# Where the row sums stand, how image 0 is read, and how the last chunk leaves: one change to a gated grid GCN kernel

## The edit

The row sums of image t+1 are taken just ahead of the mix that uses them, instead of those of image t+2 after it. The left add of the top third is issued in three pieces (12, 3 and 16 rows) instead of two (15 and 16). Image 0 is loaded in halves of thirds, after a first piece of four rows, and its adds are made by these halves; three more columns of statistics hold the second halves' sums. The shift of image 1 and the bias of image 0 are mixed later. The last image's second chunk is taken before x is added into its last third, and its last chunk is taken by single banks, each stored by SyncE. Counts of semaphores and columns that follow from this are left out here.

```diff
+    FIRST = 4 * W
...
+    EXTRA = 3
+    SECOND = -EXTRA
...
+        def wait_first_half(engine, j):
+            if j == 0:
+                engine.wait_ge(first_rows_in, 16)
+            engine.wait_ge(first_half_in[j], 16)
...
+        def sums(t):
+            return stat(t, -extra(t), extra(t) + SUMS)
...
 # SyncE
-            FIRST = TPIX // 2
             sp.dma_start(x_third(0, 0, 0, FIRST), x_dram[0, :, 0:FIRST]).then_inc(first_rows_in, 16)
-            sp.dma_start(x_third(0, 0, FIRST, TPIX - FIRST), x_dram[0, :, FIRST:TPIX]).then_inc(x_in[0][0], 16)
-            load(0, 1)
-            load(0, 2)
+            sp.dma_start(x_third(0, 0, FIRST, HPIX - FIRST), x_dram[0, :, FIRST:HPIX]).then_inc(first_half_in[0], 16)
+            sp.dma_start(x_third(0, 0, HPIX, HPIX), x_dram[0, :, HPIX:TPIX]).then_inc(x_in[0][0], 16)
+            for j in range(1, THIRDS):
+                at = j * TPIX
+                sp.dma_start(x_third(0, j, 0, HPIX), x_dram[0, :, at:at + HPIX]).then_inc(first_half_in[j], 16)
+                sp.dma_start(x_third(0, j, HPIX, HPIX), x_dram[0, :, at + HPIX:at + TPIX]).then_inc(x_in[0][j], 16)
...
+            for b in range(BANKS):
+                sp.wait_ge(last_banks_taken, b + 1)
+                at = PIX - CPIX + b * BANK
+                sp.dma_start(out_dram[LAST, :, at:at + BANK], x_third(LAST, 0, at, BANK)).then_inc(last_banks_stored, 16)
...
 # ScalarE
             guess_rstd(0)
-            take_shift(1)
             seed(0, 0)
             take_hidden(0)
             exp_gate(0)
             act.wait_ge(params_in, 16)
             scale_weights(0)
+            take_shift(1)
             square(1, 0)
...
-                    store(t, 2, PER_THIRD)
+                    store_last(6)
+                    store_last(7)
...
 # VectorE
+            def add_first(j, half):
...
+                at = W if (j, half) == (0, 0) else half * HPIX
+                n = (half + 1) * HPIX - at
+                here, up, left = x_third(0, j, at, n), x_third(0, j, at - W, n), x_third(0, j, at - 1, n)
+                nc.vector.scalar_tensor_tensor(out=s_third(0, j, at, n), in0=up if j == 2 else here, scalar=1.0,
+                                               in1=left if j == 2 else up, op0=ALU.mult, op1=ALU.add,
+                                               accum_out=stat(0, SECOND + j if half else T0 + j)).then_inc(
+                                                   rest_summed if j else first_summed, 1)
...
+            def take_last_bank(b):
+                q = CHUNKS - 1
+                dve.wait_ge(last_banks_mixed, b + 1)
+                cells = slice(b * BANK, (b + 1) * BANK)
+                x = x_chunk(LAST, q)[:, cells]
+                nc.vector.scalar_tensor_tensor(out=x, in0=ps_chunk(q)[:, cells], scalar=of(bias, LAST), in1=x,
+                                               op0=ALU.add, op1=ALU.add).then_inc(last_banks_taken, 1)
...
-            TOP_ROWS = TROWS // 2
+            MIDDLE, END = 13, TROWS // 2
             def start_top(t):
-                add_left(t, 0, 1, TOP_ROWS - 1)
+                add_left(t, 0, 1, MIDDLE - 1)
+            def middle_top(t):
+                add_left(t, 0, MIDDLE, END - MIDDLE)
             def end_top(t):
-                add_left(t, 0, TOP_ROWS, TROWS - TOP_ROWS)
+                add_left(t, 0, END, TROWS - END)
             sum_first_row(0)
-            add_up(0, 0)
-            add_up(0, 1)
-            add_up_and_left(0)
+            for j in range(THIRDS):
+                add_first(j, 0)
+                add_first(j, 1)
             sum_last_row(0)
             start_top(0)
             take_var(0)
-            sum_first_row(1)
             take_dev(0)
             refine_rstd(0)
+            sum_first_row(1)
+            middle_top(0)
             end_top(0)
...
                 add_left(t, 1, 0, TROWS)
                 take(t, 1)
-                if t == 0:
-                    sum_rows(1)
                 add_up(t + 1, 1)
                 add_up_and_left(t + 1)
+                sum_rows(t + 1)
                 take(t, 4)
                 start_top(t + 1)
                 take_var(t + 1)
-                if t + 2 < IMAGES:
-                    sum_rows(t + 2)
+                middle_top(t + 1)
                 take_dev(t + 1)
                 refine_rstd(t + 1)
                 end_top(t + 1)
...
             add_left(LAST, 1, 0, TROWS)
+            take(LAST, 1)
             add_x_in_last()
-            for q in range(CHUNKS):
+            for q in range(2, CHUNKS - 1):
                 if kind(LAST, q) == ADDED:
                     take(LAST, q)
+            for b in range(BANKS):
+                take_last_bank(b)
...
 # TensorE
             mix_stats(0)
-            mix_shift(1)
             pe.wait_ge(params_in, 16)
             mix_hidden(0)
             mix_gate(0)
-            mix_bias(0)
+            mix_shift(1)
             for t in range(IMAGES):
                 after = {}
+                if t == 0:
+                    after[0, 1, 1] = lambda: mix_bias(0)
```

More of the change, by code:

```diff
@@ L57, in gated_grid_gcn, with extra @@
     STATS = EPS_COLUMN + 1
+    EXTRA = 3
+    SECOND = -EXTRA
+    def extra(t):
+        return EXTRA if t == 0 else 0
     def order(t):
@@ L86, in gated_grid_gcn @@
         mean_mix = sb("mean_mix", [CH, CH])
-        stats = sb("stats", [CH, IMAGES * STATS])
-        means_junk = sb("means_junk", [CH, SUMS])
-        dev_junk = sb("dev_junk", [CH, SUMS])
+        stats = sb("stats", [CH, EXTRA + IMAGES * STATS])
+        means_junk = sb("means_junk", [CH, EXTRA + SUMS])
+        dev_junk = sb("dev_junk", [CH, EXTRA + SUMS])
         squares_junk = sb("squares_junk", [CH, HALVES + 1])
@@ L119, in gated_grid_gcn @@
         first_rows_in = sem("first_rows_in")
+        first_half_in = [sem(f"first_half_in{j}") for j in range(THIRDS)]
         x_in = [[sem(f"x_in{n}_{j}") for j in range(THIRDS)] for n in range(SLOTS)]
@@ L158, in gated_grid_gcn @@
         dve_took = sem("dve_took")
+        last_banks_mixed = sem("last_banks_mixed")
+        last_banks_taken = sem("last_banks_taken")
+        last_banks_stored = sem("last_banks_stored")
         def x_third(t, j, first, n):
@@ L166, in x_rows @@
             return x_third(t, 0, row * W, n * W).rearrange("p (r w) -> p r w", w=W)
+        def wait_first_half(engine, j):
+            if j == 0:
+                engine.wait_ge(first_rows_in, 16)
+            engine.wait_ge(first_half_in[j], 16)
         def wait_x(engine, t, j):
+            if t == 0:
+                wait_first_half(engine, j)
             engine.wait_ge(x_in[t % SLOTS][j], 16 * (t // SLOTS + 1))
@@ L200, in stat @@
         def stat(t, n, count=1):
-            return stats[:, t * STATS + n:t * STATS + n + count]
+            at = EXTRA + t * STATS + n
+            return stats[:, at:at + count]
+        def sums(t):
+            return stat(t, -extra(t), extra(t) + SUMS)
         def mixed(t, n):
@@ L237, in square @@
             def square(t, h):
-                if t == 0 and h == 0:
-                    act.wait_ge(first_rows_in, 16)
+                if t == 0 and h % 2 == 0:
+                    wait_first_half(act, h // 2)
                 else:
-                    wait_x(act, t, h * THIRDS // HALVES)
+                    wait_x(act, t, h // 2)
                 if h == 0:
@@ L252, in take_moments @@
                     act.wait_ge(moments_ready, t)
-                nc.scalar.activation(means_junk[:, :], ps_mean[:, 0:SUMS], ACT.Identity,
+                n = extra(t) + SUMS
+                nc.scalar.activation(means_junk[:, 0:n], ps_mean[:, 0:n], ACT.Identity,
                                      accum_out=of(moments, t)).then_inc(moments_ready, 1)
@@ L298, in take, with store, store_last @@
                 nc.scalar.activation(x_chunk(t, q), ps_chunk(q), ACT.Identity, bias=of(bias, t)).then_inc(act_took, 1)
[L300 to L309, removed]
+            def store(t, j):
+                for q in third_at(t, j):
+                    wait_taken(act, t, q)
+                if t:
+                    act.wait_ge(out_stored[j], 16 * t)
+                at = j * TPIX
+                act.dma_start(out_dram[t, :, at:at + TPIX], x_third(t, 0, at, TPIX)).then_inc(out_stored[j], 16)
+            def store_last(q):
+                wait_taken(act, LAST, q)
+                if q == 6:
+                    act.wait_ge(out_stored[2], 16 * LAST)
+                act.dma_start(out_dram[LAST, :, q * CPIX:(q + 1) * CPIX], x_chunk(LAST, q)).then_inc(out_stored[2], 16)
             act.dma_start(mean_mix[:, :], mean_mix_dram).then_inc(mean_mix_in, 16)
@@ L365, in _ @@
                     take(t, 6)
-                    store(t, 2, PER_THIRD)
+                    store_last(6)
+                    store_last(7)
             act.wait_ge(out_stored[0], 16 * IMAGES)
             act.wait_ge(out_stored[1], 16 * IMAGES)
-            act.wait_ge(out_stored[2], 16 * (LAST + PER_THIRD))
```

(52 more changed lines are left out.)

## The program it belongs to

```python
def _gn(v, G=32, eps=1e-5):
    B_, C_, H_, W_ = v.shape
    g = v.reshape(B_, G, C_ // G, H_, W_)
    m = jnp.mean(g, axis=(2, 3, 4), keepdims=True)
    s = jnp.var(g, axis=(2, 3, 4), keepdims=True)
    return ((g - m) / jnp.sqrt(s + eps)).reshape(v.shape)

def _L0_conv_ref(x, w_fc1, w_fc2, gcn_w, gcn_b):          # x: (32, 128, 96, 96) float32
    y = x.mean(axis=(2, 3))
    y = sigmoid(relu(y @ w_fc1.T) @ w_fc2.T)
    xg = x * y[:, :, None, None]
    src, dst = _grid_edges(h, w)                          # from above, from the left, and from itself
    deg = segment_sum(ones, dst); dinv = rsqrt(deg)
    norm = dinv[src] * dinv[dst]
    xw = xf @ gcn_w                                       # xf: xg as (b, h*w, c)
    out = segment_sum(xw[:, src, :] * norm[None, :, None], dst) + gcn_b
    return out                                            # back as (b, c, h, w)

x = x + _L0_conv_ref(_gn(x), w_fc1, w_fc2, gcn_w, gcn_b)
```

## The kernel as it stood

| | |
|---|---|
| time, median of 3 | 740.45 us (739.31 to 742.12) |
| profiled execution | 741.38 us, its span 739.5 us |
| granted clock of TensorE, mean | 0.987 |
| busy: TensorE, VectorE, ScalarE, GpSimd | 705.4, 699.3, 658.2, 417.0 us (95, 95, 89, 56%) |
| chain that ended last | TensorE 54%, DMA 37%, ScalarE 3%, VectorE 2%, issue 2% |
| DMA | 302.84 MB, 410 GB/s on average; 427 GB/s from 49 to 350 us |

### Its profile

The page is one execution under the profiler, slowest core; times in us unless marked ns, Lnnn a source line. Parts: engine busy times, 40 slices in busy tenths (PEclk is TensorE's granted clock), DMA queues, the critical chain, the costliest instruction groups (busy, mean ns, idle before and its releaser), DMA issues.

```text
span 739.5 us, 7857 instructions
## 1 busy us (share of the span) xinstructions
PE 705.4 (95%) x1788; PEld 315.6 (43%) x1788; DVE 699.3 (95%) x748; ACT 658.2 (89%) x1022; POOL 417.0 (56%) x549
## 2 busy tenths in 40 slices
PE   2899999999999999999999999999998999999995
PEld 0444444444444444444444444444444444444442
DVE  5899999999999999999999999999999999999994
ACT  6799999999999998999999889899898998999971
POOL 2617765456765555665545665446654556654570
PEclk8699999999999999999999999999999999999999
DMA  9999999999999999999999999999999999999657
GB/s 371 427 413 430 429 428 429 427 431 429 429 429 427 424 429 421 431 425 423 420 417 427 430 412 415 422 422 426 429 400 419 413 408 430 427 423 419 258 209 303
DMA packets 28414, 302.84 MB, mean 410 GB/s; under 512 B 3152, under 2 KB 3280, under 8 KB 4048
## 3 DMA queue, kind: packets, MB, share of 16 engines
q1 hardware_dynamic: 14112, 151.26, 49.3%
q10 hardware_dynamic: 14256, 151.07, 48.1%
HBM read 151.32 MB, written 150.99 MB: 409 GB/s over the span
## 4 chain that ended last, share of the span: by engine, by line
PE 54%; DMA 37%; ACT 3%; DVE 2%; issue 2%; ACTq 0%; SPq 0%; DVEq 0%
PE ps L679 39%; DMA out<-x_slots 20%; DMA x_slots<-in_x 17%; PE ps L684 13%; ACT x_slots L298 2%; PE ps_gate L650 1%; ACT junk L246 1%; PE ps_mean L641 1%; PE ps_gate L660 0%; DVE s_ring L515 0%; PE ps_gate L655 0%; DVE s_ring L506 0%; ACT ps L293 0%; DVE x_slots L528 0%; DVE pooled L557 0%
## 5 line engine op out<-in xcount | busy, mean ns | idle before, releaser
L679 PE MATMUL ps<-s_ring,w_scaled 128*128 128x512 f32 x1152 | 545.9, 602 | 0.5 <-issue 0.4
L679 PEld LDWEIGHTS ps<-s_ring,w_scaled 128*128 128x128 f32 x1152 | 212.6, 191 | 233.4 <-issue 233.3
L246 ACT ACTIVATE junk<-x_slots,shift 128x1536 bf16<-128x1536 f32 x192 | 300.3, 1564 | 4.5 <-DMA x_slots<-in_x 1.1
L298 ACT ACTIVATE x_slots<-ps,bias 128x1024 f32<-128x1024 f32 x189 | 208.2, 1102 | 16.8 <-PE ps L679 9.8
L506 DVE TENSOR_TENSOR s_ring<-s_ring,x_slots 128x1425 f32<-128x1425 f32 (+2 forms) x96 | 215.3, 2242 | 0.0
L495 DVE SCALAR_TENSOR_TENSOR s_ring<-x_slots 128x2976 f32<-128x2976 f32 x64 | 211.3, 3301 | 2.9 <-DMA x_slots<-in_x 2.1
L684 PE MATMUL ps<-x_slots,w_plus_eye 128*128 128x512 f32 x372 | 192.5, 599 | 0.0
L433 POOL TENSOR_TENSOR s_ring<-s_ring,edge 128x64 f32<-128x64 f32 x32 | 13.4, 418 | 223.8 <-DVE s_ring L506 223.8
L528 DVE SCALAR_TENSOR_TENSOR x_slots<-ps,bias,x_slots 128x1024 f32<-128x1024 f32 x99 | 126.4, 1278 | 4.8 <-PE ps L679 4.8
L379 POOL TENSOR_TENSOR stats<-x_slots 128x1 f32<-128x1 f32 x32 | 103.3, 3227 | 8.6 <-DMA x_slots<-in_x 8.6
L515 DVE SCALAR_TENSOR_TENSOR s_ring<-x_slots 128x3072 f32<-128x3072 f32 x32 | 107.3, 3355 | 0.8 <-PE ps L679 0.4
(11 more groups left out here) (53 smaller groups left out, 333.9 us busy)
## 6 DMA issues: line engine op xcount, KB each, us to landing
x_slots<-in_x SPq DMA_DIRECT2D x95, 1536.0 KB, 12.1
out<-x_slots ACTq DMA_DIRECT2D x95, 1536.0 KB, 14.5
x_slots<-in_x SPq DMA_DIRECT2D x2, 768.0 KB, 5.3
out<-x_slots ACTq DMA_DIRECT2D x3, 512.0 KB, 5.4
params<-in_params SPq DMA_DIRECT2D x1, 256.5 KB, 12.4
mean_mix<-in_mean_mix ACTq DMA_DIRECT2D x1, 64.0 KB, 4.8
```

The costliest lines, as they stand in the source:

```text
L246: nc.scalar.activation(junk[:, :], x_third(t, 0, h * HPIX, HPIX), ACT.Square, bias=of(shift, t), accum_out=stat(t, SQUARES + h)).then_inc( ...
L298: nc.scalar.activation(x_chunk(t, q), ps_chunk(q), ACT.Identity, bias=of(bias, t)).then_inc(act_took, 1)
L679: last = nc.tensor.matmul(bank, w_scaled[t % 2][:, :], s_third(t, j, pixel, BANK), start=how != SEEDED, stop=how != MIXED, skip_group_chec ...
```

## On the chip

Change in run time: -0.99%.

The changed kernel took 733.26 us, median of four runs (732.01 to 734.33), against 740.42 us before: a ratio of 0.9901, 95% interval 0.9876 to 0.9925. The mean granted clock of TensorE is 0.997 in the profiled execution against 0.987 before.

What follows compares the result with a forecast made beforehand. The prediction took TensorE to set the pace in the middle, interrupted by a late load. From 740.5 us it took 9 (middle), 2.8 (head) and 2 (tail), giving 726.7; it predicted 727 us, range 721 to 735.

Steps and rivals of the forecast that it cites:

- The cause: Middle: VectorE's row sum, queued ahead of the deviation step, wants a load a whole image early; those waits, 11.5 us, should go.
- The middle: Images 1 to 31: ending the waits for loads, less VectorE's added piece per image, counted as 9 us.
- The bound: Middle: the waits' cost over 30 images, 22.21 us each against 21.83 for the last, put at 11.5 us.
- The charge for the piece: Middle: VectorE, 96% busy, gets one more piece per image, so 9 us is counted of the 11.5.
- for which there is now room: Middle: DMA needs 22.1 us an image at 427 GB/s and may fall behind by 0.2 us an image.
- DMA caps the gain, at some 733 us: Whole kernel: the nearer rival, that DMA limits the gain, at some 733 us; no chance of its own given.
- The head: Start, image 0 to the first chunk: a shorter last add and steps off the path, together 2.8 us.
- The second: Head: next image's row sum and mix, and the bias mix, leave the first chunk's path (0.24, 0.37, 0.59 us).
- The first part: Head: image 0's last add takes 3.36 us after its third lands; half is left, 1.6 us less.
- which an unbroken TensorE carries to the end: Head to end: the head's 2.8 us would last through the whole run because TensorE is not interrupted.
- The tail: End: half of the last take remains, the last store is half as large, the middle third's edge is freed; some 2 us.
- the middle third's edge: Tail: this edge is no longer held up; part of the tail's some 2 us, without a size of its own.

## Afterwards

### Why the prediction came out inside its range, at about half the gain it forecast

The forecast was 727 us, a gain of 13.8 us; the measured gain is 7.2 us, and 733.26 us lies in the upper part of the range of 721 to 735.

**The cause was right.** The prediction said that VectorE's row sums, queued ahead of the deviation step, wanted a load an image too early, and that taking them an image later ends those waits. It does, and it is the main cause of the 7.2 us: moving the row sums alone took 6.8 us off the kernel before (734.49 against 741.33), and putting them back alone in the changed kernel brought it to 742.43 us. The profile of before hid this behind TensorE and VectorE at 95% busy each; what told it was one pair of lines in the chain, a load and then the deviation step.

**The middle: 9 us forecast, 6.7 measured, and the reasons for the 9 were wrong.** That the two are this close is partly luck, since a charge that should not have been made stood in for a loss that was not foreseen. The prediction took 11.5 us to be there to win and cut 2.5 for VectorE's added piece. The bound was good: with the wait for the earlier store moved two images back, the stretch between the mixes of images 1 and 31 fell from 666.4 to 654.1 us, 12.3 us. The charge for the piece had the wrong sign. With two stores in flight, three pieces gave 654.1 us and two pieces 661.3: a third piece makes VectorE's sum of work longer, but it brings the variance step 0.3 us forward and fills VectorE's 0.37 us of idling for ScalarE's guess, so that TensorE gets the pooled value earlier in its fixed order. Before the change the row sum filled that gap: with the row sums moved alone the stretch took 661.2 us, 22.04 an image, so only 5.2 us of the 11.5 came without something else in their place. The Trainium skill, Perfetto Trace Analysis, section Optimizing Scalar/DVE Operations, has this for engines that are not saturated but cause bubbles on others: breaking up instructions may let work finish sooner. The runs here show 0.24 us an image for it, (661.3 - 654.1) / 30, with VectorE busy for 98 to 99% of the middle.

**The step that failed: "for which there is now room".** The prediction saw that at 427 GB/s an image's bytes take 22.1 us, more than TensorE's 21.8, and let DMA fall behind by 0.2 us an image. The loads did have room. The stores had none: before it issues a store, ScalarE waits for the store of the same third one image back. As the backlog grew, a store came to take 22.0 us in the median from 350 to 700 us (16.6 before the change, and 16.6 from 49 to 350 us after it), which is one image. From then on stores held up ScalarE, its takes and seeds, eight times for 7.8 us in all, and through them TensorE. It cost 659.7 - 654.1 = 5.6 us, most of what the third piece was worth. It took both the queue of bytes and the wait one image back: with the wait two images back and the same bytes the kernel took 726.71 us, and with almost a quarter of the bytes left out and the wait unchanged, 728.43 us with the same stretch.

The forecast's nearer rival, "DMA caps the gain, at some 733 us", gave the measured time, but it named only half of the cause: DMA caps the gain here through a rule of the program's own. An image's 9.44 MB in 21.80 us would be 433 GB/s. From 49 to 350 us DMA moved 429 GB/s, which is 22.0 us an image, so at the measured rate a backlog builds up whatever waits for it; over 32 images the loads and a second store in flight have room for it. The Trainium skill, DMA: Bandwidth & Descriptors, section Specifications, states a ceiling of 435 GB/s for the fabric; the measured 429 GB/s is 1.4% below it.

**The head: 2.8 us forecast, 2.4 in the profiled pair, and most of that by luck.** The forecast had two parts. The second, 1.2 us for a row sum and two small matmuls taken off the path to the first chunk, gave 0.1: from the first mix of statistics to TensorE's first chunk it is 6.3 us instead of 6.4. Those steps were not on that path. In all eight profiles the first chunk starts 0.1 us after GpSimd has finished the first row of s. The first part, 1.6 us, depends on when the data lands. The last add behind its load is shorter by 1.6 us in every run, but the last half of image 0 landed about 1 us later in most: GpSimd's first work on it began at 14.67 us in the changed kernel's profile and at 15.63 to 16.25 us in the five other kernels that share this head, against 14.70 and 14.74 us in the two with the old one. The first mix of statistics, 16.84 us in the changed kernel's profile, stood at 17.80 to 18.43 us in those five: the profiled execution of the changed kernel was the lucky one.

The gap of 2.4 us at the mix of image 1 (42.64 against 40.25) also has the clock in it: with the old head at full clock (1.00 from 22 to 32 us, with only the row sums moved) that mix stood at 41.39 us, and in the kernel before at 42.64 us (0.56 there). The same ten matmuls take 6.20 us in the one and 7.48 us in the other. At full clock the new head brings the mix to 40.25 and 41.25 us, 0.1 to 1.1 us ahead of the old.

And the step "which an unbroken TensorE carries to the end" failed. With the last image's add put back ahead of the take, which touches nothing before that image, image 1 was mixed at 41.86 us, 1.6 us later than in the changed kernel, and image 31 at 699.99 against 699.94 us. The pace falls from 21.8 us an image at image 20 in the changed kernel, and at image 22 in the one that started later. Where a queue of stores sets the pace, a head start only makes the queue longer.

**The tail: 2 us forecast, 0.9 us lost.** From the last statistics mix to the end of the span it is 31.36 us instead of 30.44. From the end of the last matmul it is 6.4 us to the end of the span instead of 7.0, which fits the half-sized take and store; but this piece varies with the last steps unchanged, from 4.8 to 6.5 us in the six kernels with the new ones and 6.5 and 7.0 us in the two with the old, so their worth is not measured well. The loss lies ahead of it. The second chunk is now taken before x is added into the last third, and that chunk was not yet mixed: VectorE idled 1.74 us, everything behind it came late, and TensorE stood still for 0.78 and 0.99 us. With the old order in the changed kernel those two waits vanish, and the last mix to the end takes 29.0 us, 1.4 less than before. The prediction looked at the middle third's edge, which did come free (TensorE's stop of 0.4 us there is gone), and not at what the moved take itself has to wait for.

The sum with what was measured: -6.7 us in the middle, -2.4 in the head as profiled, +0.9 in the tail gives -8.2 us between the two profiled spans (739.5 and 731.3). The medians differ by 7.2 us, since the profiled execution of before (741.38 us) was itself 1.0 us above its median. Against the forecast's terms the tail fell short by 2.9 us, the middle by 2.3 and the head by 0.4. The largest single loss is the stores' 5.6 us; in the middle term it was partly offset by the third piece, which gave time instead of costing any.

### What to carry over

When waits for loads vanish and TensorE gets faster than the bytes, the backlog goes to whichever wait has the least slack; look up how far back each store waits, and give it one more in flight before judging the next gain. Where a small step on one engine waits for another engine's answer, put a piece of long work of the right length between them: the idle time is small, but it comes back with every image. Before a take is moved ahead of other work, check that what it takes is already there.

### What was not expected of the hardware

The mean granted clock of single executions lay at 0.982 to 1.000; the kernel before alone had both 0.982 and 0.999. In two profiles with the same old head, with the first statistics mixed at 18.42 and 18.45 us and TensorE's bulk work begun at 24.86 and 24.89 us, it was 0.50 in one (1.2 GHz) and 1.00 in the other (2.4 GHz) from 26 to 30 us, and the mix of image 1 stood at 42.64 and 41.39 us. So about 1.2 us of a head's measured gain can be the clock.

Image 0 read in halves of thirds moved the same bytes, but its last piece landed 0.9 to 1.5 us later than with whole thirds in five of six profiles. Which of the loads queued behind it took that time was not tried.
